# Delta-rule stage: where TensorE's short products stand among the products of a recurrence

**Profile.** One profiled execution on the slowest core, in us unless ns is written; L12 is line 12 of the kernel. 1 busy time (PEld: TensorE's weight loads), 2 busy tenths in 40 slices (PEclk: granted clock), 3 DMA queues, 4 the chain that ended last, 5 costly groups with the idle time before them and its releaser, 6 DMA issues. The chain is left out here.

```text
span 3609.6 us, 85178 instructions
## 1 busy us (share of the span) xinstructions
PE 3428.2 (95%) x37232; PEld 1644.9 (46%) x37232; DVE 1886.7 (52%) x3186; ACT 1434.1 (40%) x3321; POOL 125.2 (3%) x457
## 2 busy tenths in 40 slices
PE   7989999996789999999999999999999869999999
PEld 4444444443344444454545454444445434444444
DVE  2221111113787888788877878887888431111111
ACT  2020000003357656766675676567666521000000
POOL 0000000000000000000000000000000000000000
PEclk9999999998889999999999999999999969999999
DMA  4030100004101111121111211111211032100000
GB/s 166 0 96 0 29 29 0 12 0 151 34 26 37 46 55 37 41 65 41 31 65 38 63 34 49 40 39 39 67 40 35 17 144 80 29 0 29 0 12 12
DMA packets 83725, 156.21 MB, mean 43 GB/s; under 512 B 8782, under 2 KB 33998, under 8 KB 79516
## 3 DMA queue, kind: packets, MB, share of 16 engines
q1 hardware_dynamic: 83356, 150.77, 12.9%
HBM read 133.71 MB, written 17.04 MB: 42 GB/s over the span
## 5 line engine op out<-in xcount | busy, mean ns | idle before, releaser
L1367 PE MATMUL psum<-dl_xt,dl_wqkv 128*128 128x512 f32 x1536 | 779.0, 625 | 9.6 <-DVE dl_qkv L1010 9.6
L541 DVE SCALAR_TENSOR_TENSOR f_act_g<-psum,f_bup,f_act_g 128x512 f32<-128x512 f32 x96 | 72.1, 751 | 929.8 <-ACT f_act_g L495 929.8
L1010 DVE SCALAR_TENSOR_TENSOR dl_qkv<-psum,dl_par,dl_qkv 128x511 f32<-128x511 f32 (+2 forms) x576 | 428.6, 744 | 39.0 <-ACT dl_tails L857 32.0
L495 ACT ACTIVATE f_act_g<-psum,f_bgate 128x512 f32<-128x512 f32 x96 | 66.0, 687 | 923.1 <-PE psum L432 923.1
L1367 PEld LDWEIGHTS psum<-dl_xt,dl_wqkv 128*128 128x128 f32 x1536 | 258.6, 190 | 249.7 <-issue 213.8
L432 PE MATMUL psum<-xnt_sb,wup 128*128 128x512 f32 x768 | 345.3, 593 | 0.0
L428 PE MATMUL psum<-xnt_sb,wgate 128*128 128x512 f32 x768 | 345.3, 593 | 0.0
L450 PE MATMUL psum<-f_wdown,f_hidden 128*128 128x512 f32 x768 | 345.0, 593 | 0.0
L1374 PE MATMUL psum<-dl_wo,dl_sg 128*128 128x512 f32 x512 | 261.0, 624 | 0.4 <-DVE dl_sg L1214 0.4
L853 ACT ACTIVATE dl_qkv<-psum,dl_par 128x512 f32<-128x512 f32 x192 | 148.8, 775 | 218.6 <-PE psum L1367 218.2
L428 PEld LDWEIGHTS psum<-xnt_sb,wgate 128*128 128x128 f32 x768 | 146.2, 190 | 183.4 <-issue 183.4
(11 more groups left out here) (200 smaller groups left out, 4494.0 us busy)
## 6 DMA issues: line engine op xcount, KB each, us to landing
dl_wqkv<-in_dw_qkv SPq DMA_DIRECT2D x192, 256.0 KB, 2.6
dl_wo<-in_dwo SPq DMA_DIRECT2D x16, 1024.0 KB, 6.2
f_weights_b<-f_weights_by_expert SPq DMA_DIRECT2D x48, 256.0 KB, 6.3
wgate<-in_wgate SPq DMA_DIRECT2D x2, 3072.0 KB, 19.3
wup<-in_wup SPq DMA_DIRECT2D x2, 3072.0 KB, 24.4
f_wdown<-in_wdown SPq DMA_DIRECT2D x2, 3072.0 KB, 13.0
x_sb<-in_x SPq DMA_DIRECT2D x4, 1024.0 KB, 9.2
x_after_experts<-x_sb SPq DMA_DIRECT2D x16, 256.0 KB, 2.0
```

What stands on the lines that cost most here:

```text
L1010: tap_ = lambda dl: dve.scalar_tensor_tensor(y_[:, dl:TT], ps[:, bank, 0:TT - dl], par[:, h, 4 * a + 3 - dl:4 * a + 4 - dl], y_[:, dl:TT], ...
L1367: last = pe.matmul(ps[:, bank, :], wq[:, n % RING, m, :], xt[:, u // HG % 2, m, :], start=(m == 0), stop=(m == KC - 1))
```

**Timings so far.**

| what | before |
|---|---|
| median of three runs | 3613.39 us |
| profiled execution, its own time | 3611.68 us |
| its span | 3609.6 us |
| delta stage with the recurrence, about | 1000 to 2860 us of the span |
| PE busy, 1600 to 1700 us | 99.01 of 100 us |
| DVE busy, 1600 to 1700 us | 86.52 of 100 us |
| ACT busy, 1600 to 1700 us | 64.83 of 100 us |
| PE waits on ScalarE's u (L1347), 1000 to 3100 us | 17.4 us in 26 |
| PE waits on VectorE's state (L1309), same stretch | 16.6 us in 26 |
| PE waits on VectorE's residual (L1336), same stretch | 25.4 us in 21 |

**Reference program.**

```python
def step(S, inp):                     # one token, per head
    qt, kt, vt, gt, bt = inp
    S = S * jnp.exp(gt)[..., None]
    vd = (vt - jnp.einsum('bhkv,bhk->bhv', S, kt)) * bt[..., None]
    S = S + kt[..., None] * vd[:, :, None, :]
    return (S, jnp.einsum('bhkv,bhk->bhv', S, qt))
...
gate = (x @ Wga @ Wgb).reshape(b, t, H, K)
var = jnp.mean(o * o, -1, keepdims=True)
o = o * lax.rsqrt(var + EPS) * o_norm_w * jax.nn.sigmoid(gate)
return o.reshape(b, t, D) @ Wo
```

**Patch.** At slots 2 to 5 and 11 the first short job moves from the place "long" (ahead of the u product) to the place "inner" (behind it). Because these slots then have an "inner" job, the program's own rule also moves the third product of the long job from ahead of the state product to behind it. No product, copy or buffer is added or removed, and the other engines keep their order.

```diff
-             (2, "long"): [("gate", p, 0, every)], (2, "end"): [("gate", p, 1, every)],
-             (3, "long"): [("gate", p, 2, every)], (3, "end"): [("gate", p, 3, every)],
-             (4, "long"): [("turn", p, 0, every)], (4, "end"): [("turn", p, 1, every)],
-             (5, "long"): [("turn", p, 2, every)], (5, "end"): [("turn", p, 3, every)],
+             (2, "inner"): [("gate", p, 0, every)], (2, "end"): [("gate", p, 1, every)],
+             (3, "inner"): [("gate", p, 2, every)], (3, "end"): [("gate", p, 3, every)],
+             (4, "inner"): [("turn", p, 0, every)], (4, "end"): [("turn", p, 1, every)],
+             (5, "inner"): [("turn", p, 2, every)], (5, "end"): [("turn", p, 3, every)],
...
-             (11, "long"): [("dec", w2, 0, every)], (11, "end"): [("dec", w2, 1, every)],
+             (11, "inner"): [("dec", w2, 0, every)], (11, "end"): [("dec", w2, 1, every)],
```

**Predicted.** TensorE was taken to bound the delta stage, with an even exchange; the only gain, slot 6's wait, summed as 12 x 0.43 = 5 us, giving 3608 us, range 3601 to 3616.

**Outcome.** New time over old: 0.9971, so close to no change.

The changed kernel takes 3603.59 us (median of eight runs, 3599.53 to 3604.66) where the kernel before, run with it, takes 3612.90 us (3610.29 to 3616.63): 9.3 us less. The ratio is 0.9971, 95% interval 0.9961 to 0.9982, so 0.29% less with 0.18% to 0.39% as its interval; the two medians alone give 0.26%. Its profiled execution took 3604.26 us, with a span of 3602.0 us.

The account below looks back on a forecast made before the run.

Parts of the forecast that it names:

- within 0.2%: Whole kernel: time staying within 0.2% of the kernel before, chance 0.58, against 0.32 faster and 0.10 slower.
- the exchange itself is even: Slots 2 to 4: pair behind u pays 1.05 us, joined long products pay back the rest, slot keeps 7.4 us.
- The time can only come from waits: TensorE, delta stage: no product is added or removed and the exchange is even, so only shorter waits can save time.
- the chain through ScalarE in slot 4: Slot 4's u product starts about 0.43 us earlier, the chain follows, and slot 6's 0.42 us wait mostly goes.
- 12 x 0.43 us: Slot 6's wait on the keys: 0.43 us saved in each of 12 steady units without beta job, 5 us.
- the short turn covers u's copy: Slots 4 and 5: turn, about 0.6 us, just covers ScalarE's copy, 0.49 us behind u's product and 0.28 us long.
- slot 12's 1.06 us stays: Slot 12: TensorE's 1.06 us wait on the residual stays, since VectorE works without a gap from slot 6 to 12.
- beta units gain nothing: Three of 15 steady units: slot 4's beta job already hides slot 6's wait, so they add nothing to the sum.

**Why the kernel became faster, and where the prediction was right and wrong.**

The prediction, 3608 us with a range of 3601 to 3616, held the measured 3603.59 us in its range and had the direction, but its sum was 5 us where 9.3 us were measured, and it took "within 0.2%" for the likeliest case where the gain was 0.29% (interval 0.18% to 0.39%). A slot here is one chunk of 32 tokens, a unit is sixteen slots, and u is the small product of each slot that ScalarE must copy before TensorE can make the state product.

**The main cause.** TensorE does the same products, busy 3428 us before and after, and the short jobs' move only shortens the way from a slot's keys to u (by 0.44 us in slots 4 and 5) and, with the third long product behind it, from the keys to the state product (by 0.86 us in slot 11). Apart from 0.05 us in each of slots 4 and 5, neither is worth anything in itself; each counts where another engine stands idle for it and has a late chain behind it. In units of the delta stage without the occasional beta job (a further job at the end of slot 4 in every fourth unit), ScalarE idled for slot 4's u before its table load and exponentials; VectorE's taps, then the state of slot 5, then the keys of slot 6 hung on that. Slot 12 became shorter apart from this, by slot 11's earlier state product, for which VectorE stood idle. In the changed kernel slot 5 is 4.4 us shorter over 14 units and slot 12 3.4 us, of 8.8 us that all gains by slot add up to. With slot 4's short job alone moved, slot 5 shortened from 7.10 to 6.71 us in these units, 4.25 us over 14 units, and with the third long product put back ahead of the state product everywhere it did so still (4.39 us). With slot 11's job alone moved, slot 12 shortened by 3.45 us over the same units; with the third product put back, that was gone (0.02 us).

**Right: the exchange itself is even.** The prediction said that the gate pair (the short job of slots 2 and 3, two products) behind u would cost 1.05 us, as the long pair did, and that the joined long products would give back the rest, so that the slot keeps its 7.4 us. In the changed kernel the gate pair takes 1.06 us, slots 2 and 3 kept their 7.43 and 7.45 us to 0.01 us in every full unit, and with these two slots alone changed the kernel took 3612.53 beside 3612.09 us. The turn (the short job of slots 4 and 5, four smaller products) takes 0.58 us behind u where it took 0.53 us ahead of it, 0.05 us more, against some 0.1 us for a pair, so slots 4 and 5 each gave 0.05 us, 0.66 us in the 14 slots 4. "The time can only come from waits" missed that much.

The Trainium skill ("TensorE: Matmul & The Clock Gate", Step-by-step: what each phase is for) says that TensorE can pull a weight load ahead of running products, but only where it does not collide with the rows in use or goes to the spare weight buffer. The trace of the kernel before agrees for the long products: behind one of them the turn's first load started at 1640.61 us, 0.43 us ahead of its product. Behind the small u product no load comes early: those of the following group start with its first product (both at 1641.92 us). That this is why a pair takes about 0.1 us more there is likely but not shown, as no run changed it.

**Right: the chain through ScalarE in slot 4.** The prediction named it with its ends: u 0.43 us earlier, so ScalarE's table load and exponentials, VectorE's taps and the state follow, and most of the 0.42 us wait of slot 6's keys goes. Measured are 0.39 us in 11 units, where the sum had 12 x 0.43 us: there are 14 full units and not 15, three of them with the beta job, and 0.05 us of the 0.44 us had already come off slot 4. The Trainium skill ("ScalarE: Activation LUTs", What ACT_TABLE_LOAD costs) gives about 1283 ns for the table load, which is the 1.28 us of the trace. It adds some 1380 ns of drain for a switch, about 2.66 us in all; in this chain that does not appear: u's copy starts at 1638.47 us, the load at 1638.77, the first exponential at 1640.06. The measurement decides.

**Right: the short turn covers u's copy.** The risk named was that the turn would be too short to hide ScalarE's copy of u in slots 4 and 5, a wait of up to 12 us in sum. There is none in the changed kernel. The margin hangs on slot 4, though: with slot 5's job alone moved the state product of slot 5 waited 0.31 us for u, because ScalarE was still late from slot 4.

**Wrong: "slot 12's 1.06 us stays".** The prediction kept TensorE's wait of 1.06 us for slot 12's residual, because VectorE works without a gap from slot 6 to 12. This step failed: before it adds the state of slot 11, VectorE stands idle for the state product. The step was read in one unit, and that one is among the fullest: its slot 12 gained 0.07 us, and three others 0.01 to 0.06, while eight gained 0.11 to 0.24 and two 0.76 and 0.81 us. What happens ahead of the state's add in slot 11 tells most of the difference. Six of the eight, with 0.21 to 0.24 us each, are the units whose slot 7 or slot 9 lasts 10.2 instead of 6.8 us; in those looked at, VectorE waits 3.0 us for the next keys there, at once or in two parts, and so comes to slot 11 with less left over. The two large ones are units 4 and 8, where TensorE stood still for 1.45 and 1.47 us, for no cause that the profile shows, right ahead of slot 11's keys or in slot 11 itself (last section). They give 1.57 of the 3.36 us, so nearly half of this gain hangs on two pauses that the change did not make: they stand in the kernel before too. Unit 4 of the kernel before, timeline of VectorE:

```profile
1574.38 0.20 DVE L1127 COPY dl_tot<-dl_dec 128x64 f32<-128x64 f32 x1
1575.27 0.69 DVE L1004 TENSOR_TENSOR dl_state<-dl_sdec,psum 128x512 f32<-128x512 f32 x1 [0.68 <-PE psum L1347]
```

and of the changed kernel:

```profile
1571.98 0.21 DVE L1127 COPY dl_tot<-dl_dec 128x64 f32<-128x64 f32 x1
1572.10 0.68 DVE L1004 TENSOR_TENSOR dl_state<-dl_sdec,psum 128x512 f32<-128x512 f32 x1
```

From there to the residual of slot 12 VectorE really works without a gap, so all that it saves ahead of this row comes off slot 12: 0.89 us becomes 0.12 us, and this slot 12 was 0.76 us shorter. It is the larger miss, 3.4 us; with slot 11's job alone moved the kernel took 3607.50 beside 3612.09 us.

**Wrong: beta units gain nothing.** Every fourth unit has one more job, for beta, at the end of slot 4. The prediction let the beta job hide the wait of slot 6's keys on slot 5's state, which it does: the slots 5 of these units gained only the 0.05 us of their own order. It overlooked that these units wait one step later, in slot 6, for the silu that ScalarE starts behind slot 5's u. With slot 5's job alone moved, slot 6 shortened by 0.30 to 0.35 us in these three units, 1.0 us in all. In the changed kernel it did so in two of the three, by 0.35 and 0.27 us. In the third, unit 3, it had gained 0.36 us too up to its state product, and lost 0.6 us behind it, where TensorE paused in the middle of a group of 64 products for nothing that the profile shows:

```profile
1409.44 0.69 PE L1417 MATMUL psum<-dl_kq,dl_qkv 128*32 128x32 f32 x55
1410.55 0.28 PE L1417 MATMUL psum<-dl_kq,dl_qkv 128*32 128x32 f32 x9 [0.42 <-issue]
```

**What to carry to other kernels.**

On a full engine, exchanging the order of two independent jobs is worth what other engines, idle at that moment, do with the product that comes earlier: look for the copy or add that stands idle for it, and follow what hangs on it, a slot further if need be. A "no gap" statement must be read in units of each kind, the ones with occasional jobs and the ones where a slot ahead lasts longer, and one unit's wait must not be multiplied by the number of units. When an effect is a few tenths of a microsecond in a slot, the difference of each slot's length between two traces shows it to some 0.01 us where the median of a run needs many repeats; the slots that hold a pause or a lower clock have to be looked at one by one.

**What the runs showed of the hardware that was not expected.**

Slot lengths repeat to 0.01 us in most slots between the seven traces, one of each kernel, but a few slots hold a stall of a microsecond or two. Two of these stand at the same places of the program in all seven traces: ahead of slot 11's keys in unit 4 (1.45 to 1.75 us), and in slot 11 of unit 8 (1.21 to 1.72 us). Slot 11 of unit 8 lasted 9.32 us in the kernel before and 11.21 us in the changed one, against 7.46 us in unit 5. Timeline of TensorE, the kernel before:

```profile
2064.35 0.40 PE L1326 MATMUL psum<-dl_ubuf,dl_amat 32*32 32x128 f32 x2 [1.47 <-issue]
2064.68 1.98 PE L1367 MATMUL psum<-dl_xt,dl_wqkv 128*128 128x512 f32 x4
```

and the changed kernel, with the granted clock of the stretches at and behind it (us, busy and number of each engine, clock, DMA share, GB/s):

```profile
2059.30 0.40 PE L1326 MATMUL psum<-dl_ubuf,dl_amat 32*32 32x128 f32 x2 [1.72 <-issue]
2059.63 3.47 PE L1367 MATMUL psum<-dl_xt,dl_wqkv 128*128 128x512 f32 x4
```

```profile
2059.50:2063.00 3.50, 3.50 (x6) 0.97 (x4) 2.75 (x6) 0.68 (x3) 0.00 (x0) 0.57 0.57 169
2064.00:2068.00 4.00, 4.00 (x24) 1.58 (x26) 2.63 (x9) 1.63 (x4) 0.00 (x0) 1.00 0.23 85
```

In both, TensorE stood still for 1.5 to 1.7 us in the middle of a group of eight products, for nothing that the profile shows. Behind the longer of the two stalls the granted clock was 0.57 from 2059.5 to 2063.0 us, for most of it the lower level of 1.2 GHz, and four long products took 3.47 instead of 1.98 us; behind the shorter it was 1.00 and they took 1.98. So a quarter of a microsecond more of standing still came with 1.9 us of the slot. The other traces mostly fit. In unit 4 the clock was 0.62 and 0.60 behind the stalls of 1.71 us (slot 4 alone changed) and 1.75 us (third product put back), and slot 11 lasted 9.14 and 9.10 instead of 7.45 us; behind a stall of 1.73 us (slot 11 alone changed) it stayed at 1.00. Behind the ten stalls of 1.21 to 1.64 us the products kept their length. What starts these stalls was not tried and stays open; DMA was busy to 0.57 at the one in the changed kernel.

The clock also explains most of the 2.22 us of slot 0 in the last unit. In the changed kernel its group of 64 products (L1382) took 3.64 us at a granted clock of 0.50, with TensorE busy throughout, where it took 1.96 us at 1.00 in the kernel before:

```profile
2826.55 3.64 PE L1382 MATMUL psum<-constants_sb,dl_qkv 128*32 128x128 f32 x64
```

This slot has the 2.22 us more in the runs with slot 4 alone and slot 11 alone changed too, and not in the other three, so no edit here accounts for it.

How long the stalls are and where the clock falls differs between traces, and the totals carry it: the medians of the runs with slot 4, slot 5 and slot 11 changed fell by 2.3, 1.6 and 4.6 us, where their slots 4, 5, 6 and 12 sum to 4.9, 1.2 and 3.2 us. The cause of each gain is therefore told by the slots, not by the totals.
